# Carrying C through DRAM in a Mamba scan on eight cores, with a fourth input bank and paired maxima

## What was changed

C is no longer split and spread by TensorE: ScalarE copies the 16 rows to `c_row`, the sync engine stores them to a DRAM buffer, waits, and loads them back to all partitions, rows 0 to 4 first and the other 11 behind them. The loads of `wgu2`, `wdn` and all later weights are issued after that, and `wgu0` directly behind `start`. The inputs of the scan take four PSUM banks in turn instead of three. Ahead of the scan, TensorE does the projections of u (an unchanged block) before those of the keys, behind four more matmuls on zeros; B's row 0 and the turning of `du` half 0 come before the products of `wq`, and the turning of half 1 behind them. On ScalarE, `raw_keys` (an unchanged block, now per half) moves behind the first decays, and the key norm's logarithm and exponential move from behind the scan into it, as its `kvar` matmul does on TensorE. The values' matmuls and the D term move from behind the last states to an earlier place in the scan. Roundings of weights are reordered. In attention the two parities of heads lie in one view, and each maximum is taken over both at once, so that two reductions stand for four. Four semaphores of logarithms become one. In the diff `turned_du`, `first_decay`, `decays` and `u_copy` hold the instructions that stood in the loops before.

```diff
+C_FIRST = 5
...
+B0, BCROWS = 32, 48
...
-            return (0, 1, 3)[(n - 1) % 3]
+            return (0, 1, 3, 4)[(n - 1) % 4]
...
-        VB = 0, 2
-        GU = 6, 7, 1, 3, 4, 5
-        DN = 0, 2
+        VB = 0, 4
+        GU = 6, 2, 1, 3, 7, 5
+        DN = 0, 4
         X2C = 1, 3
-        QB, VAR2, QV, VBB = 5, 4, 6, 7
+        QB, VAR2, QV, VBB = 5, 2, 6, 7
...
-            for name, dst, src in (("start", st_in[:, :], start), ("wkv", wkv[:, :], w_kv), ("wkvd", wkvd[:, :], w_kvd), gate_up(0),
-                                   ("xz", xzs[:, :, :], xz), ("cons", con[:, :], cons), ("wq", wqT[:, :, :], w_q), gate_up(1), gate_up(2),
-                                   ("wdn", raw_dn[:, :], w_dn), ("xo", xT[:, :, :], xo_in), ("wo", wo[:, :, :], w_o), ("wgate", wgate[:, :, :], w_gate),
+            def load(name, dst, src):
+                s.dma_start(dst, src).then_inc(came[name], 16)
+            for name, dst, src in (("start", st_in[:, :], start), gate_up(0), ("wkv", wkv[:, :], w_kv), ("wkvd", wkvd[:, :], w_kvd), ("xz", xzs[:, :, :], xz),
+                                   ("cons", con[:, :], cons), ("wq", wqT[:, :, :], w_q), gate_up(1)):
+                load(name, dst, src)
+            s.wait_ge(sem["c_row"], 1)
+            s.dma_start(c_dram, c_row[:, :]).then_inc(sem["c_dram"], 16)
+            s.wait_ge(sem["c_dram"], 16)
+            for name, n0, n1 in (("csb_a", 0, C_FIRST), ("csb_b", C_FIRST, NS)):
+                rows = c_dram[n0:n1, :].rearrange("(a n) l -> a (n l)", a=1).to_broadcast([P, (n1 - n0) * OWN])
+                load(name, csb[:, n0:n1, :].rearrange("p n l -> p (n l)"), rows)
+            for name, dst, src in (gate_up(2), ("wdn", raw_dn[:, :], w_dn), ("xo", xT[:, :, :], xo_in), ("wo", wo[:, :, :], w_o), ("wgate", wgate[:, :, :], w_gate),
...
                 g.memset(vst[:, 0, :, HD:], 0.0).then_inc(sem["zeros"], 1)
-                g.memset(mxf[:, :, :, :], 0.0).then_inc(sem["zeros"], 1)
+                g.memset(mxf[:, :, :], 0.0).then_inc(sem["zeros"], 1)
...
                 g.tensor_scalar(halfD[:, :], vec[:, V_D:V_D + 2], 0.5, None, ALU.mult).then_inc(sem["small"], 1)
+                rounding_step(0, 0)
...
                     g.wait_ge(sem["sp_abs"], e + 1)
                     g.tensor_scalar(sp_m[:, e, :], sp_x[:, e, :], SMALL, None, ALU.is_gt).then_inc(sem["sp_mask"], 1)
-                rounding_step(0, 0)
+                rounding_step(0, 2)
...
                 for n in range(NS - 1):
                     yield T["scan"] + T["d"] * n + 1
...
-                    yield T["scan"] + T["d"] * (10.4 + 1.5 * step) + 1
+                    yield T["scan"] + T["d"] * (7.4 + 1.5 * step) + 1
...
-                loaded(a, "small")
-                a.activation(selC[:, :], cst[0:CROWS, C_SEL:C_SEL + NS], ACT.Copy).then_inc(sem["act_const"], 1)
...
                 conv_tanh(0)
+                magnitude(0)
+                u_copy(0)
+                conv_tanh(1)
+                a.preload_act_table_set("natural_log_exp_and_others")
+                softplus_terms(0)
+                a.wait_ge(sem["c_ps"], 1)
+                a.activation(c_row[:, :], ps[0:NS, CPB, L - OWN:L], ACT.Copy, scale=0.5).then_inc(sem["c_row"], 1)
+                a.activation(bTs[B0:BCROWS, 0:P], ps[B0:BCROWS, CPB, 0:P], ACT.Copy, scale=vec[B0:BCROWS, V_PAST:V_PAST + 1]).then_inc(sem["bT_sb"], 1)
+                a.activation(bTs[B0:BCROWS, P:L], ps[B0:BCROWS, CPB, P:L], ACT.Copy, scale=0.5).then_inc(sem["bT_sb"], 1)
+                u_copy(1)
+                softplus_terms(1)
...
+                a.wait_ge(sem["act_const"], 2)
...
-                conv_tanh(1)
-                a.preload_act_table_set("natural_log_exp_and_others")
-                magnitude(0)
...
-                    a.wait_ge(sem["u"], e + 1)
-                    a.activation(ps[:, UP[e], 0:L], u2[:, e, :], ACT.Copy).then_inc(sem["u_ps"], 1)
-                softplus_terms(0)
-                a.wait_ge(sem["c_ps"], 1)
-                a.activation(cstack[:, :], ps[0:CROWS, CPB, L - OWN:L], ACT.Copy, scale=0.5).then_inc(sem["c_hi"], 1)
...
-                a.wait_ge(sem["k_ps"], 1)
-                loaded(a, "cons")
...
+                first_decay(0)
+                turned_du(0)
+                first_decay(1)
+                raw_keys(0)
+                turned_du(1)
+                decays(1)
+                raw_keys(1)
+                for n in range(2, NS):
                     yield T["scan"] + T["d"] * n - 1
                     if n >= 3:
...
                         scaled(n + 3)
-                yield T["y"] - 0.2
-                a.wait_ge(sem["kvar"], 1)
-                a.activation(flat(kr[:, :, :]), ps[:, KC, :], ACT.Ln, bias=con[:, K_QK:K_QK + 1]).then_inc(sem["kln"], 1)
-                a.wait_ge(sem["kln"], 1)
-                a.activation(flat(kr[:, :, :]), flat(kr[:, :, :]), ACT.Exp, scale=-0.5).then_inc(sem["krstd"], 1)
...
-                yield at(7)
-                a.wait_ge(sem["bqr"], 1)
+                yield at(6.3)
+                magnitude(6)
+                yield at(7.5)
+                a.wait_ge(sem["h"], 1)
                 magnitude(2)
-                yield at(9.5)
-                magnitude(6)
                 yield at(15.3)
-                a.wait_ge(sem["cb_sb"], 4)
                 magnitude(1)
...
+                yield T["scan"] + T["d"] * 8
                 scale(halfgs[:, :], vec[:, V_GS:V_GS + MF], 0.5)
...
-                yield T["scan"] + T["d"] * 4.2
...
-                yield T["scan"] + T["d"] * 14.6
+                yield T["scan"] + T["d"] * 6.8
                 a.wait_ge(sem["kc"], 1)
                 a.activation(flat(ksq[:, :, :]), ps[:, KB, :], ACT.Square).then_inc(sem["ksq"], 1)
+                yield T["scan"] + T["d"] * 11.1
+                a.wait_ge(sem["kvar"], 1)
+                a.activation(flat(kr[:, :, :]), ps[:, KC, :], ACT.Ln, bias=con[:, K_QK:K_QK + 1]).then_inc(sem["kln"], 1)
+                yield T["scan"] + T["d"] * 12.1
+                a.wait_ge(sem["kln"], 1)
...
                 v.tensor_scalar(bt[:, 1, :], ps[:, BTB, NS:2 * NS], 0.5, None, ALU.mult).then_inc(sem["bt"], 1)
-                v.wait_ge(sem["c_hi"], 1)
-                lo = cstack[32:CROWS, :]
...
+                v.tensor_tensor(flat(khat[:, :, :]), ps[:, KB, :], flat(kr[:, :, :]), ALU.mult).then_inc(sem["khat"], 1)
                 v.wait_ge(sem["zg"], 1)
                 v.wait_ge(sem["act_const"], 1)
                 v.wait_ge(sem["yacc"], NS)
                 for e in range(2):
                     v.scalar_tensor_tensor(yo[:, e, :], ps[:, YB, e * P:e * P + P], tg[:, 0:1], zg[:, e, :], ALU.mult, ALU.mult).then_inc(sem["yz"], 1)
-                v.wait_ge(sem["krstd"], 1)
-                v.tensor_tensor(flat(khat[:, :, :]), ps[:, KB, :], flat(kr[:, :, :]), ALU.mult).then_inc(sem["khat"], 1)
                 rounded(1)
                 rounded(3)
...
                 def maxima(k):
                     v.wait_ge(sem["s_ps"], RG * (k + 1))
-                    for par in range(2):
-                        s = ps[:, RG * k:RG * k + RG, par * L:par * L + L]
-                        for w, (k0, k1) in enumerate(((0, MAIN), (MAIN, L))):
-                            c = HD * (1 - par) + w
-                            v.tensor_reduce(mxf[:, k, par, c::2 * HD], s[:, :, k0:k1], AX_X, ALU.max, negate=True).then_inc(sem["mx"], 1)
+                    s = ps[:, RG * k:RG * k + RG, :].rearrange("p i (b c) -> p b i c", b=2)
+                    m = mxf[:, k, :].rearrange("p (b c) -> p b c", b=2)
+                    for w, (k0, k1) in enumerate(((0, MAIN), (MAIN, L))):
+                        v.tensor_reduce(m[:, :, w:2 * HD * RG:2 * HD], s[:, :, :, k0:k1], AX_X, ALU.max, negate=True).then_inc(sem["mx"], 1)
...
                 pe.wait_ge(sem["zero"], 1)
-                keep_up(7, 4, D)
...
                     pe.matmul(ps[:, DTP[e], 0:L], ident, vec[:, V_DTB + e:V_DTB + e + 1].to_broadcast([P, L]), start=True, stop=False)
+                keep_up(7, 4)
+                pe.wait_ge(sem["setup"], 1)
+                for k in range(K2):
+                    pe.wait_ge(sem["u"], k + 1)
+                    for e in range(2):
+                        mm = pe.matmul(ps[:, DTP[e], 0:L], wc[:, k, e * P:e * P + P], u2[:, k, :], start=False, stop=(k == K2 - 1))
+                        if k == K2 - 1:
+                            mm.then_inc(sem["dt_pre"], 1)
...
+                pe.wait_ge(sem["bT_sb"], 2)
+                pe.matmul(ps[:, B0B, 0:L], cst[B0:BCROWS, C_SEL:C_SEL + 1].to_broadcast([NS, P]), bTs[B0:BCROWS, :], start=True, stop=True).then_inc(sem["b0"], 1)
+                def turned_du(e):
+                    pe.wait_ge(sem["du"], e + 1)
+                    for t in range(T2):
+                        mm = pe.transpose(ps[:, DUT, e * L + t * P:e * L + t * P + P], du[:, e, t * P:t * P + P], ident)
+                    mm.then_inc(sem["duT_ps"], 1)
+                pe.wait_ge(sem["bt"], 2)
```

(93 more changed lines are left out.)

99 lines of the change are left out of this document (47 added, 52 removed).

## The program it belongs to

```python
# layer 0: Mamba over the context, gated by the normed x
xc = causal_conv4(ctx @ in_proj_w.T);  u = silu(xc + conv_b)
dt_low, Bm, Cm = split(x_proj_w @ u, [8, 24])
dt = softplus(dt_low @ dt_proj_w.T + dt_proj_b)
for t in range(256):                      # per channel d (256) and state n (16)
    state = state * exp(dt * A) + (dt * u) * B[n, t]
    y[d, t] = sum_n state[d, n] * C[n, t]
x = x + tanh(g_xattn[0]) * (y + D * u) * silu(layernorm(x))
x = x + tanh(g_ffn[0]) * ffn_fp8(layernorm(x))     # weights rounded to e4m3
# layer 1: 16 heads of 16 channels, 240 keys and, in a softmax of their own, 16 more
x = x + tanh(g_xattn[1]) * attention(layernorm(x), ctx)
x = x + tanh(g_ffn[1]) * moe(layernorm(x))         # 8 experts, top 2, and 2 shared
```

## Baseline

| | us |
|---|---|
| time, median of 3 runs (120.12 to 127.89) | 122.39 |
| the profiled execution's own time | 120.06 |
| its span, slowest core (core 1) | 118.2 |
| spans of the eight cores | 114.3 to 118.2 |
| PE busy in the span | 102.3 |
| DVE busy | 64.3 |
| ACT busy | 62.0 |
| POOL busy | 48.2 |

### One profiled run, no edit

How to read it: one execution, slowest core, us unless ns; L and a number is a source line. 1 busy time by engine, 2 the same in 40 slices (tenths; PEclk the granted TensorE clock), 3 DMA queues, 4 the chain that set the end, 5 groups by cost and what they waited for, 6 DMA issues and landing times.

```text
span 118.2 us, 1990 instructions; the slowest of 8 cores (114.3 to 118.2 us)
## 1 busy us (share of the span) xinstructions
PE 102.3 (87%) x734; PEld 83.8 (71%) x734; DVE 64.3 (54%) x138; ACT 62.0 (52%) x151; POOL 48.2 (41%) x65
## 2 busy tenths in 40 slices
PE   6889995699999999745997996993889999999991
PEld 5556884389779999532777995992779876676780
DVE  0017259964516589876298944049619328952401
ACT  2135869745008999992559751360296523342510
POOL 7000049928912975999999940025000010000000
PEclk9999999555579999999999999999999999999999
DMA  2999999999993000000000000000000000000001
GB/s 47 231 254 305 303 325 336 325 319 334 329 354 136 0 3 0 6 3 0 0 0 0 0 0 0 6 0 0 0 6 6 0 0 0 0 0 0 0 0 44
DMA packets 2760, 10.85 MB, mean 92 GB/s; under 512 B 440, under 2 KB 952, under 8 KB 2368
## 3 DMA queue, kind: packets, MB, share of 16 engines
q1 hardware_dynamic: 2448, 10.35, 27.5%
q10 hardware_dynamic: 304, 0.39, 1.2%
HBM read 10.61 MB, written 0.13 MB: 91 GB/s over the span
## 4 chain that ended last, share of the span: by engine, by line
PE 64%; ACT 9%; DVE 8%; POOL 7%; issue 5%; DMA 5%; DVEq 0%; POOLq 0%
PE ps L1158 10%; PE ps L983 6%; PE ps L1148 5%; DMA st_in<-in_start 5%; PE ps L1013 5%; ACT dA L486 3%; PE ps L1098 3%; POOL pb L354 3%; PE ps L1000 2%; PE ps L1030 2%; PE ps L1086 2%; DVE mxf L771 2%; PE ps L956 2%; PE ps L904 2%; PE ps L911 2%
## 5 line engine op out<-in xcount | busy, mean ns | idle before, releaser
L719 DVE TENSOR_TENSOR_SCAN hb<-dA,ps 128x512 f32<-128x512 f32 x15 | 17.9, 1213 | 10.4 <-PE ps L983 6.5
L983 PEld LDWEIGHTS ps<-diag,duT 128*128 128x128 f32 x96 | 15.0, 232 | 2.8 <-issue 1.5
L983 PE MATMUL ps<-diag,duT 128*128 128x128 f32 x96 | 15.8, 320 | 0.5 <-ACT duT L480 0.5
L354 POOL TENSOR_TENSOR pb<-hb,csb 128x256 f32<-128x256 f32 x15 | 10.9, 738 | 9.5 <-ACT csb L490 7.3
L1000 PE MATMUL ps<-pb,cst 128*128 128x256 f32 x32 | 10.8, 420 | 3.7 <-POOL pb L354 3.7
L486 ACT ACTIVATE dA<-dt_sb,negA 128x255 f32<-128x255 f32 x30 | 13.0, 502 | 0.0
L1158 PE MATMUL ps<-w13s,bT 128*128 128x352 f32 x40 | 12.6, 461 | 0.0
L1158 PEld LDWEIGHTS ps<-w13s,bT 128*128 128x128 f32 x40 | 7.4, 190 | 3.4
L1000 PEld LDWEIGHTS ps<-pb,cst 128*128 128x128 f32 x32 | 5.1, 197 | 5.3 <-POOL pb L354 5.0
L570 ACT ACTIVATE raw_gu<-ps,r_half 128x176 f32<-128x176 f32 x10 | 4.1, 408 | 8.3 <-PE ps L1158 8.3
L664 DVE SCALAR_TENSOR_TENSOR cv<-ps,st_in,cv 128x255 f32<-128x255 f32 (+2 forms) x6 | 2.8, 480 | 7.3 <-ACT cv L443 7.2
(11 more groups left out here) (235 smaller groups left out, 225.0 us busy)
## 6 DMA issues: line engine op xcount, KB each, us to landing
w13s<-in_w SPq DMA_DIRECT2D x2, 1760.0 KB, 21.4
w2s<-in_w SPq DMA_DIRECT2D x1, 1792.0 KB, 28.0
raw_gu<-in_w_gu SPq DMA_DIRECT2D x3, 512.0 KB, 10.8
raw_dn<-in_w_dn SPq DMA_DIRECT2D x1, 768.0 KB, 13.5
wo<-in_w_o SPq DMA_DIRECT2D x1, 512.0 KB, 14.1
con<-in_cons SPq DMA_DIRECT2D x1, 406.0 KB, 9.9
st_in<-in_start SPq DMA_DIRECT2D x1, 288.0 KB, 5.6
wkv<-in_w_kv SPq DMA_DIRECT2D x1, 256.0 KB, 7.0
```

Source lines behind the costliest of these rows:

```text
L354: g.tensor_tensor(pb[:, n % 3], hb[:, n % 3, :, L - OWN:], c, ALU.mult).then_inc(sem["p"], 1)
L719: v.tensor_tensor_scan(flat(hb[:, n % 3]), flat(dA[:, n % 3]), ps[:, input_bank(n), :], 0.0, ALU.mult, ALU.add).then_inc(sem["h"], 1)
L983: mm = pe.matmul(to, duT[:, t, e * P:e * P + P], diag[:, t, DIAG.index(n), :], start=True, stop=True)
```

## A guess before measuring

It took TensorE, at half clock, to bound the scan from about 21 to 34 us. Gains of 10.9 us less 2.5 given back left about 8.4 us off 120.1: 112 us, range 108 to 116.5.

## On the chip

Faster: a run takes 8.6% less time than it did.

| | before | after |
|---|---|---|
| time, median, us (lowest to highest of 4 runs each) | 121.81 (120.12 to 127.89) | 110.32 (110.2 to 111.97) |
| the profiled execution's own time | 120.06 | 110.2 |
| its span, slowest core | 118.2 | 108.3 |
| spans of the eight cores | 114.3 to 118.2 | 105.2 to 108.3 |
| mean granted clock of the cores | 0.926 to 0.955 | 0.984 to 1.000 |

The ratio to before is 0.914, with a 95% interval from 0.903 to 0.924.

The account below looks back on a forecast made before the run.

Parts of the forecast that it names:

- The clock stays up once the gap is filled: TensorE ahead of the scan: work filling its idle stretch keeps the clock from halving, 4.3 us in all.
- The spreads of C give 2.1 and 1.0 us more: TensorE in the scan: two spreads of C in the slow stretch go, 2.1 us; the later two, with ScalarE copies, perhaps 1.0.
- Other limits take 2.5 us back: In the scan: TensorE's inputs, VectorE's scans, ScalarE's decays and GpSimd's rounding, delaying products, cost 2.5 us of the gain.
- The round trip of C is hidden: Before the first product: C's rows, ready near 17 us, return through DRAM before they are needed near 23 us.
- Key variance and D term leave the tail, 1.26 us: Tail of the scan: key variance leaving it gives 0.86 us, the D term about 0.4.
- Key product off VectorE's queue, 0.7: Behind y: the key product no longer stands in VectorE's queue, giving 0.7 us.
- maxima, 0.5: Attention: paired maxima save only fixed costs of a reduction, about 0.5 of 4.9 us.
- The start comes 1.0 us earlier: Start of the scan: about 1.0 us earlier, since key projections no longer stand ahead of the step sizes.

## Looking back

### Why the prediction was right

The prediction was 112 us, range 108 to 116.5, and faster by over 2%; measured were 110.3 us. The bottleneck that it named held, TensorE at half clock early in the scan. That the number lies so near is in part luck: several terms of its sum were wrong, in both directions.

- **Main cause.** The gain lies in the scan: by the medians of the eight cores its sum y is complete at 46.7 instead of 55.2 us. It took two things, one behind the other. First, TensorE was freed in the scan's first third, where it ran at half clock. Zeros put into its gaps ahead of the scan, with nothing else changed, kept the granted clock at 1.00, cut the time from the first input to y from 35.2 to 30.8 us, and took the fastest core from 113.4 to 109.2 us. Second, ScalarE and GpSimd then set the pace, and the new places of their side work (the copy of the query bias, the magnitudes and the rounding of weights) took the time from GpSimd's first product to y from 27.8 to 25.5 us: with these put back alone the kernel took 114.0 us instead of 110.3. These places were put back together, so which of them matters most stays open.
- **The clock stays up once the gap is filled: right.** It was sized 4.3 us and measured 4.4 in the scan of the median core. The rival, that the loads at full share lower it, fell twice: the clock stayed up with loads at 323 to 353 GB/s and fell in a kernel whose loads had paused. The granted clock went to 0.5, 1.2 of 2.4 GHz, behind a stretch of 3 us with 1.38 us of work. By that the trace agrees with the Trainium skill, page "TensorE: Matmul & The Clock Gate", section "What's actually happening": half rate is the state at rest, and work on the array lifts it.
- **The spreads of C give 2.1 and 1.0 us more: wrong as a sum.** C through DRAM alone brought the median core 3.2 us in the scan, but it had shortened the stretch at half clock too. With the clock up as well, the spreads were worth 0.4 us at most, and the fastest core stood at 109.3 us, where the clock alone had put it. The two relieve one engine, and other engines stop the scan there.
- **Other limits take 2.5 us back, among them the rounding moved to mid-scan: the step that failed.** The move gives; with the old places of rounding, magnitudes and bias the kernel took 3.7 us more. Of that, 2.3 us lie in the scan, and most of the rest in gate matmuls at half clock behind it, on five of the eight cores instead of three. I read the rounding's new place as a delay for the products and didn't follow ScalarE's wait of 7.5 us for the bias in the trace before. It was ScalarE's largest wait of the scan, the chain passed through it, and it still stood at 3.7 us once TensorE was fast.
- **The round trip of C is hidden: wrong on six of eight cores, without a measurable effect on the time.** The rows were ready at 14.5 us on the slowest core, and its first product could have begun at 20.8, 1.1 us behind its first scan, but began at 21.9; on five more cores it was 0.9 to 1.6 us late. With loads that need no round trip the scan of the median core took 25.8 instead of 27.6 us; the kernel's time was 110.6 us, no shorter, and in the profiled execution the slowest core was one whose first loads landed late.
- **Key variance and D term leave the tail, 1.26 us: true of them, but not gained.** Between the last sums stand now the values' matmuls, 0.86 + 0.43 us, which stood behind y before, and the stretch behind y is only 0.34 us shorter without them.
- **Key product off VectorE's queue, 0.7, and maxima, 0.5: too large.** That 0.34 us is all that the stretch behind y gave, and the maxima gave 0.13 us: each reduction over 1,920 numbers per partition takes 2.16 us, against 1.16 for 960.
- **The start comes 1.0 us earlier: right in size for the median core (1.15), too small for late ones.** With TensorE's old order put back alone (key projections ahead of the step sizes) the slowest core lost 3.2 us and the fastest 0.8, because key projections waited for their weights with the step sizes behind them; a part can be the scatter of the first loads. From fastest to slowest core it is 5.7 us before, 5.9 with the old order put back, and 3.5 in the changed kernel.

The errors offset: of the spreads' 3.1 us at most 0.4 were there, and of the tail's 1.3 little; against that, the 2.5 us that were to be taken back were instead 2.3 given in the scan.

### What to carry to other kernels

When two parts of a change relieve the same engine, ask the trace for the longest wait of the next engine before adding their gains: here ScalarE's 7.5 us wait for a small copy looked like part of TensorE's slowness, but half of it stayed when TensorE was fast, and new places for this copy, the magnitudes and the rounding gave 2.3 us in the scan. Work that is there anyhow belongs into TensorE's gaps, and work that depends on a load belongs behind the work that doesn't, since the slowest core is often one whose load came late. Judge such a kernel by fastest, middle and slowest core, for the time alone could not show a part worth 4 us on the fastest. And measure a part from an event inside the stage (here from the first product to y): the fastest core mixes the stage with the luck of its first load.

### What the hardware showed that I had not expected

- The first load of 288 KB takes 3.1 to 6.4 us to land, differently from core to core and from run to run. In the kernel before, the two cores where it took 5.6 us were the two slowest, 118.2 and 116.4 us. It isn't the only reason: in the changed kernel the slowest core had it after 3.8 us.
- The granted clock in the records can miss a slow stretch: on core 5 of the kernel before with zeros in TensorE's gaps, two matmuls took 2.07 us instead of the 1.03 of core 4, and the row says 1.00. The Trainium skill, page "TensorE: Matmul & The Clock Gate", section "Seeing it yourself", says that the trace's events of the clock were observed to be unreliable; here the durations decide.
- Spreading 5 rows of 512 bytes from DRAM to 128 partitions (320 KB) took 4.1 to 6.1 us from issue to landing, and the 8 KB store ahead of it 1.4 to 2.1. The Trainium skill, page "DMA: Bandwidth & Descriptors", section "Anatomy of one DMA — SWDGE (gpsimd) path", puts one transfer at about 2.0 us plus its bytes at 436 GB/s. That page's figures, an estimate of 2.8 us for the load, were measured for another issuing path, and the load took 1.5 to 2.2 times as long here.
- In the changed kernel the clock fell on three of eight cores at 49 to 55 us, behind 3 us with 1.27 to 1.30 us of work. The same stretch with 1.27 us of work left it at 1.00 on cores 0 and 2. On the three cores the gate matmuls took 7.2 us instead of 5.6, and the slowest core was among them. In the kernel before it fell on four cores at 48 to 55 us, ahead of the end of the scan, and the gate matmuls took 5.6 us on all eight.
